# Eight-core transformer layer: projection jobs in four pieces beside attention, and other waits for two loads

### What does this kernel compute?

```python
def reference(x, ...):
    xn = layernorm(x)
    q, k, v = (split_heads(xn @ W.T + b) for ...)        # 16 heads of 64
    q, k = rope(q, k)
    s = softmax(q @ k.T / 8) @ v                         # over 4096 keys
    s = merge_heads(s) @ Wo.T + bo
    xa   = act_qdq(xn)                                   # scale from the global maximum
    up   = act_qdq(xa @ lpbq_dequant(w_up).T)            # 3072 rows, blocks of 32, 4 bits
    gate = act_qdq(xa @ lpbq_dequant(w_gate).T)
    gate = act_qdq(gate * fixed_qdq_u16(sigmoid(gate)))
    o    = act_qdq(gate * up)
    return x + s * silu(o @ lpbq_dequant(w_down).T)
```

### Which lines change?

Each A job is cut into four pieces of two matmuls. The pieces and the T jobs form one list, which is spread over the 416 steps, so a step has one or two entries; the bank is released to ScalarE after the fourth piece, and the waits stand ahead of the first. The first two weight copies of ScalarE stand ahead of its wait for the last rotary unit. Five weight tiles instead of three are scaled during the key and query units, and the steps after it do less. The load of `wo_sb` is issued ahead of the last stores of the quantized output, and `yb` lies in another place, so that the first combine no longer waits for the last normalization.

```diff
--- before.py
+++ after.py
@@ -181,7 +181,7 @@
     s_sb = [at(f"s_sb{i}", [128, D], BF16, o0 + 40960 + i * 2048) for i in range(2)]
     xres = [at(f"xres{i}", [128, D], BF16, o0 + 45056 + i * 2048) for i in range(2)]
     gsl = [at(f"gsl{i}", [128, D], F32, o0 + 49152 + i * 4096) for i in range(2)]
-    yb = [at(f"yb{i}", [128, D], F32, o0 + 57344 + i * 4096) for i in range(2)]
+    yb = [at(f"yb{i}", [128, D], F32, o3 + 24576 + i * 4096) for i in range(2)]
 
     ps = lambda n: nc.alloc_psum_tensor(n, [128, 1024], F32).ap()
     P0, P1, P2, P3 = ps("P0"), ps("P1"), ps("P2"), ps("P3")
@@ -243,8 +243,12 @@
     job_no = {job: i for i, job in enumerate(jobs)}
     J0 = job_no["A", 4 * START - 1] + 1
     NST = MIX * NK
-    job_step = {i: (i - J0) * NST // (NJ - J0) for i in range(J0, NJ)}
-    job_of = {st: i for i, st in job_step.items()}
+
+    pieces = [(i, p) for i in range(J0, NJ) for p in range(4 if jobs[i][0] == "A" else 1)]
+    piece_step = {ip: n * NST // len(pieces) for n, ip in enumerate(pieces)}
+    pieces_of = {st: [ip for ip in pieces if piece_step[ip] == st] for st in range(NST)}
+    job_step = {i: piece_step[i, 3 if jobs[i][0] == "A" else 0] for i in range(J0, NJ)}
+    jobs_of = {st: [i for i in range(J0, NJ) if job_step[i] == st] for st in range(-4, NST + 4)}
     step_of_T = {q: job_step.get(job_no["T", q], -1) for q in range(NQ_W)}
 
 
@@ -446,6 +450,9 @@
                 store_t2(t)
                 if t + 4 < NP:
                     load_t1_up(t + 4)
+            if ci == NBLK:
+                sp.wait_ge(S_("pv_done"), NBLK)
+                sp.dma_start(wo_sb, woT.rearrange("(c p) e -> p c e", p=128)).then_inc(S_("wo_in"), 16)
             for t in OUT.get(ci, ()):
                 if t == 0:
                     max_and_spread(sp, "m5", 1, 3)
@@ -463,8 +470,6 @@
                     load_t2(t + 4)
 
 
-        sp.wait_ge(S_("pv_done"), NBLK)
-        sp.dma_start(wo_sb, woT.rearrange("(c p) e -> p c e", p=128)).then_inc(S_("wo_in"), 16)
         for k in range(4):
             sp.wait_ge(S_(f"o_out{k}"), 16 * NP // 4)
         load_group(1)
@@ -639,10 +644,11 @@
                 norms(u - 3)
 
 
-        def job(i):
+        def job(i, part=None):
             kind, n = jobs[i]
             bank = job_bank(i)
-            if i >= 2:
+            cs = range(ND) if part is None or kind == "T" else range(2 * part, 2 * part + 2)
+            if i >= 2 and cs[0] == 0:
                 pe.wait_ge(S_("job_copied"), i - 1)
             if kind == "T":
                 pe.wait_ge(S_("dq_back"), n + 1)
@@ -651,11 +657,13 @@
                                      wdq[n % 3][:, c * 128:(c + 1) * 128], ident)
             else:
                 k, a = divmod(n, 4)
-                pe.wait_ge(S_("job_copied"), job_no["T", place["g", k]] + 1)
-                for c in range(ND):
+                if cs[0] == 0:
+                    pe.wait_ge(S_("job_copied"), job_no["T", place["g", k]] + 1)
+                for c in cs:
                     m = pe.matmul(bank, wT[k % 3][:, c, :], x_q[:, c, a * 512:(a + 1) * 512],
                                   start=(c == 0), stop=(c == ND - 1))
-            m.then_inc(S_("job_pe"), 1)
+            if cs[-1] == ND - 1:
+                m.then_inc(S_("job_pe"), 1)
 
         pe.wait_ge(S_("xq_made"), 48)
         for i in range(J0):
@@ -693,9 +701,11 @@
             if g + 2 < NG:
                 pair_ready(g + 2)
                 scores(g + 2)
+            first = j == 0 and ci >= 1 or g == NST - 1
+            if first:
+                for ip in pieces_of.get(g, ()):
+                    job(*ip)
             if j == 0 and ci >= 1:
-                if g in job_of:
-                    job(job_of[g])
                 if ci < MIX:
                     pe.wait_ge(S_("o_copied"), ci)
                 elif ci <= MIX + 1:
@@ -709,8 +719,9 @@
                           start=(j == 0), stop=(j == NK - 1))
             if j == NK - 1:
                 m.then_inc(S_("pv_done"), 1)
-            if g in job_of and not (j == 0 and ci >= 1):
-                job(job_of[g])
+            if not first:
+                for ip in pieces_of.get(g, ()):
+                    job(*ip)
 
 
         for it in range(NM + 1):
@@ -832,11 +843,12 @@
 
         act.wait_ge(S_("xq_made"), 48)
         square(NU - 2)
+        job_copy(0)
+        job_copy(1)
         act.wait_ge(S_("rope_add"), NU)
         for k in range(3):
             act.wait_ge(S_(f"k_shift{k}"), 64 * NU // 3)
-        for i in range(3):
-            job_copy(i)
+        job_copy(2)
         square(NU - 1)
         for i in range(3, J0):
             job_copy(i)
@@ -852,8 +864,8 @@
                 act.activation(pt[j % 4], (P0, P1)[j % 2], AF.Exp, bias=scbc[:, 8 + pp:9 + pp],
                                scale=0.125)._wait_ge(S_("score_pe"), g + 1) \
                     .then_inc(S_("exp_done"), 1)
-                if g - 2 in job_of:
-                    job_copy(job_of[g - 2])
+                for i in jobs_of.get(g - 2, ()):
+                    job_copy(i)
                 if g in tanh_at:
                     t = tanh_at[g]
                     act.wait_ge(S_("gate_q"), t + 1)
@@ -1051,6 +1063,10 @@
         dve.wait_ge(S_("tab_in"), 16 * 4)
         rope_cos(0)
         XQ0 = 8
+        early = [(op, q) for q in range(5) for op in (dq_step, dq_scale, dq_back) if q < 3 or op != dq_back]
+        early_at = {}
+        for n, op_q in enumerate(early):
+            early_at.setdefault(XQ0 + 16 + n * 21 // len(early), []).append(op_q)
         for u in range(NU):
             m = u - XQ0
             mine = 0 <= m < 16
@@ -1072,9 +1088,8 @@
             if u == 3:
                 xs_scale()
 
-            if NU - 24 <= u < NU - 4 and u % 2 == 0:
-                q, k = divmod((u - NU + 24) // 2, 3)
-                (dq_step, dq_scale, dq_back)[k](q)
+            for op, q in early_at.get(u, ()):
+                op(q)
         norm_red(NGR - 1)
         dve.tensor_reduce(nkq[0:16, 12:13].unsqueeze(2), nkq[0:16, 0:8].unsqueeze(1), AX.X, ALU.max) \
             ._wait_ge(S_("norm_red"), NGR).then_inc(S_("bound_dve"), 1)
@@ -1093,9 +1108,9 @@
         for n in range(4 * START):
             gu_max(n)
             if n % 3 == 0:
-                if q > 3:
+                if q > 4:
                     dq_step(q)
-                dq_scale(q)
+                    dq_scale(q)
                 dq_back(q)
                 q += 1
             if n == 7:
@@ -1122,9 +1137,9 @@
         rcp_at = {tile_behind(ci) + 1: ci for ci in range(MIX - 1)}
         for g in range(NST + 3):
             ci, j = divmod(g, NK)
-            i = job_of.get(g - 3)
-            if i is not None and jobs[i][0] == "A":
-                gu_max(jobs[i][1])
+            for i in jobs_of.get(g - 3, ()):
+                if jobs[i][0] == "A":
+                    gu_max(jobs[i][1])
             if q < NQ_W and step_of_T[q] <= g + 9:
                 if q in rcp_at:
                     norm_rcp(rcp_at[q])
@@ -1259,7 +1274,6 @@
         def combine(i):
             if i == 0:
                 dve.wait_ge(S_("bo_in"), 16)
-                dve.wait_ge(S_("norm_mul"), 2 * NBLK)
             dve.wait_ge(S_("wo_pe"), i + 1)
             dve.tensor_tensor(s_sb[i % 2], (P0, P1)[i % 2], bias_bc, ALU.add).then_inc(S_("s_copied"), 1)
             dve.wait_ge(S_("silu_done"), i + 1)
```

### What did one profiled run look like?

How to read it: one execution, slowest core, us unless ns; L and a number is a source line. 1 busy time by engine, 2 the same in 40 slices (tenths; PEclk the granted TensorE clock), 3 DMA queues, 4 the chain that set the end, 5 groups by cost and what they waited for, 6 DMA issues and landing times.

```text
span 2015.7 us, 27857 instructions; the slowest of 8 cores (1990.6 to 2015.7 us)
## 1 busy us (share of the span) xinstructions
PE 1850.4 (92%) x8864; PEld 664.0 (33%) x8864; DVE 1206.0 (60%) x1539; ACT 1484.2 (74%) x1661; POOL 235.2 (12%) x320
## 2 busy tenths in 40 slices
PE   6998999699999999999999877679999999989998
PEld 3443333233333333333333211112222222234443
DVE  5773876545655656555554588886688664332223
ACT  6753555378888888878888999999999999930000
POOL 0000000001111111111111111120121112120000
PEclk9999999999999999999999999999999999999999
DMA  7865455743435434443334477868999979993231
GB/s 191 214 171 130 127 141 149 199 170 116 123 123 188 129 111 138 157 136 126 117 119 147 133 234 234 274 227 271 309 318 314 334 236 275 274 297 103 95 115 68
DMA packets 178289, 369.70 MB, mean 183 GB/s; under 512 B 53988, under 2 KB 78564, under 8 KB 176100
## 3 DMA queue, kind: packets, MB, share of 16 engines
q1 hardware_dynamic: 159204, 313.12, 49.6%
q0 software_dynamic: 18944, 54.81, 10.0%
HBM read 208.20 MB, written 146.93 MB: 176 GB/s over the span
## 4 chain that ended last, share of the span: by engine, by line
PE 58%; DMA 19%; ACT 11%; DVE 7%; issue 4%; SPq 1%; POOL 0%; DVEq 0%; ACTq 0%; POOLq 0%
PE P L656 16%; DMA t_scr<-gtmp 8%; PE P L616 8%; ACT pt L852 7%; PE P L727 7%; PE P L706 7%; PE P L672 6%; DMA gin<-t_scr 5%; PE P L708 4%; PE P L594 4%; PE P L744 3%; ACT gtmp L860 2%; DVE gtmp L1193 2%; PE P L650 1%; PE P L629 1%
## 5 line engine op out<-in xcount | busy, mean ns | idle before, releaser
L852 ACT ACTIVATE pt<-P,scbc 128x1024 bf16<-128x1024 f32 x1024 | 1073.8, 1285 | 3.8 <-PE P L674 3.8
L672 PE MATMUL P<-ktq 64*128 64x512 bf16 x1024 | 388.2, 379 | 105.0 <-ACT pt L852 63.4
L706 PE MATMUL P<-pt,vpair 128*128 128x512 bf16 x1024 | 399.6, 390 | 8.1 <-DVE ev L1120 7.6
L674 PE MATMUL P<-ktq 64*128 64x512 bf16 x1024 | 396.7, 388 | 0.0
L708 PE MATMUL P<-pt,vpair 128*128 128x512 bf16 x1024 | 389.1, 380 | 0.0
L656 PE MATMUL P<-x_q,wT 128*128 128x512 bf16 x1536 | 366.6, 383 | 5.0 <-ACT wT L825 4.4
L1089 DVE TENSOR_REDUCE amx<-eb 128x1 f32<-128x512 f32 x192 | 130.4, 683 | 283.8 <-ACT eb L831 283.7
L672 PEld LDWEIGHTS P<-ktq 64*128 64x128 bf16 x1024 | 94.6, 92 | 544.7 <-issue 538.4
L831 ACT ACTIVATE eb<-P 128x512 f32<-128x512 f32 x192 | 114.6, 598 | 137.5 <-PE P L656 130.0
L656 PEld LDWEIGHTS P<-x_q,wT 128*128 128x128 bf16 x1536 | 150.5, 99 | 189.5 <-issue 13.9
L706 PEld LDWEIGHTS P<-pt,vpair 128*128 128x128 bf16 x1024 | 97.9, 96 | 241.0 <-issue 240.3
(11 more groups left out here) (106 smaller groups left out, 1868.1 us busy)
## 6 DMA issues: line engine op xcount, KB each, us to landing
gin<-t_scr SPq DMA_DIRECT2D x96, 512.0 KB, 9.8
up_scr<-eb SPq DMA_DIRECT2D x96, 256.0 KB, 2.9
gate_scr<-eb SPq DMA_DIRECT2D x96, 256.0 KB, 2.8
gin<-gate_scr SPq DMA_DIRECT2D x48, 512.0 KB, 5.5
t_scr<-gout SPq DMA_DIRECT2D x48, 512.0 KB, 3.7
gout<-up_scr SPq DMA_DIRECT2D x48, 512.0 KB, 11.0
t_scr<-gtmp SPq DMA_DIRECT2D x48, 512.0 KB, 8.2
v_scr<-vst SPq DMA_DIRECT2D x32, 384.0 KB, 3.8
```

The costliest lines, as they stand in the source:

```text
L672: pe.matmul(sc[:, 0:QB], b[0:64, j * 128:(j + 1) * 128], b[0:64, q0:q0 + QB], start=True, stop=True, tile_position=(0, 0))
L674: pe.matmul(sc[:, QB:2 * QB], b[64:128, j * 128:(j + 1) * 128], b[64:128, q0:q0 + QB], start=True, stop=True, tile_position=(64, 0)).then_ ...
L706: pe.matmul(acc[:, 0:QB], vb[:, j, 0:128], pt[j % 4][:, 0:QB], start=(j == 0), stop=(j == NK - 1))
L852: act.activation(pt[j % 4], (P0, P1)[j % 2], AF.Exp, bias=scbc[:, 8 + pp:9 + pp], scale=0.125)._wait_ge(S_("score_pe"), g + 1) \
```

### How fast was the old version?

| what | value |
|---|---|
| median of 3 runs | 2026.65 us (2025.93 to 2137.79) |
| profiled execution, its own time | 2016.75 us |
| span of its slowest core | 2015.7 us |
| spans of all cores | 1990.6 to 2015.7 us |
| busy PE / ACT / DVE / POOL | 92% / 74% / 60% / 12% |
| exp (L852) | 1024 of 1285 ns, 1073.8 us |
| job matmuls (L656) | 1536 of 383 ns, 366.6 us |
| copies of A jobs (L831) | 192 of 598 ns, 114.6 us |

### What happened to the run time?

Run time went down by 0.6%.

| what | before | after |
|---|---|---|
| median of 5 runs | 2027.29 us | 2015.63 us |
| ratio of the times | | 0.994, 95% interval 0.9923 to 0.9958 |
| profiled execution, its own time | 2016.75 us | 2015.21 us |
| span of its slowest core | 2015.7 us (core 2) | 2014.2 us (core 4) |

The account below looks back on a forecast made before the run. The prediction took TensorE to set the pace in all three places the change acts. Gains of 1 us in the mix, 4 at attention's start and 4.6 at the end, about 9.6 us, gave 2017 us, between 2007 and 2031.

Parts of the forecast that it names:

- The stage where attention and the up and gate projections share TensorE (the mix): In the mix, cutting the jobs removes no matmul and only evens out what a step holds; 1 us of gain.
- The bound: In the mix, all the cut can win is TensorE's idle time, 4.3 + 5.3 = 9.5 us.
- the block change: In the mix, where the accumulator's copy is awaited: two pieces instead of a whole job now fill the gap.
- The start of attention: Ahead of the mix: earlier weight copies and fewer scalings and reductions in VectorE's series start attention 4 us earlier.
- the 3 us of the forecast: Ahead of the mix: with weight copies ahead of the last rotary unit's wait, jobs start about 3 us earlier.
- later jobs also wait for stores: Ahead of attention: later jobs wait for their stores to land, which the removed scalings and reduction do not shorten.
- The end: At the output projection: its weights land before the first down projection ends, so its 4.6 us wait goes.
- the 5 us of the forecast: At the end: the load of the output projection's weights is issued about 5 us earlier.
- The way to a slower kernel: A piece behind a T job waits for the copy two jobs back: 67 places at 0.6 us, 40 us, for 2057.
- That an earlier start passes through the stage between: Between the mix and the end, ScalarE sets the stage, and an earlier start passes through it.

### Why was the prediction right, and which term of its sum was not?

The prediction gave 2017 us against 2015.63 measured, and a fall of 9.6 us against one of 11.7 (8.5 to 15.6 by its interval). The main cause of the fall is that TensorE stands still less at the 12 changes of attention blocks in the stage that it shares with the up and gate projections: cutting each projection job into four pieces shortened that stage by 5.3 us. The prediction named three gains in three stages, and there are three. Put into the kernel before one at a time, the pieces gave 6.1 us, the earlier weight copies and scalings 3.4 and the earlier load of the output projection's weights 4.2, and all together 13.1 us beside them; each is known to 2 or 3 us, and within that they add up. That the sum came within 2 us is in part luck: with 5.3 us for its mis-sized term it would have given 2012.8 us.

- **The stage where attention and the up and gate projections share TensorE (the mix): mis-sized, 1 us predicted, 5.3 measured** (709.4 to 704.1 us with the pieces alone). It is the largest term. The bound held: the prediction put TensorE's idle time there, 9.5 us, as the most that could be won. The step that failed was the block change, where TensorE waits until VectorE has copied the accumulator out: the prediction took it that two pieces now fill this wait where a whole job did, and so gave it nearly nothing. The runs showed two things in its place. First, the wait holds pieces of two steps, four in eight of the 12 changes, as much as a whole job; and in four changes where before only eight short transposes stood in it there are two or three pieces beside them. Second, VectorE does its work in order, and before, in three changes, it was still at the scaling of a weight tile when the accumulator was ready, so that its copy started up to 3.1 us behind the block's last value matmul, not 0.55, and not even a whole job filled that; with the pieces one of the three copies came on time, which nobody had planned. Over their work, the steps at the changes took 7.5 us in the kernel before and 2.9 with the pieces alone. With whole jobs kept, and only the copy put ahead of that scaling, the mix took 704.6 us (3.3 us at the changes). With the whole change but the pieces of a block's first step moved behind its value matmuls, which halves what fills the wait, it took 710.2 us (8.0 us). So the gain of the pieces is what they do at the block changes; the other steps gave about 1 us at most, and whether their evenness did that is not shown.
- **The start of attention: right, 4 us predicted, 4.0 measured** with only two weight copies put ahead of ScalarE's wait for the last rotary unit and more weight tiles scaled early (45.4 to 41.4 us from the end of the projections to the first exp). In the total it gave 3.4 us, only just clear of noise (0.2 to 6.5). The jobs started 3.2 us earlier, against the 3 us of the forecast. The prediction held back some gain because later jobs also wait for stores, and that held: before attention the copy of a job waited 3.7 us for a store from its buffer before and 7.2 us after, on the mean of eight cores.
- **The end: right in size, 4.6 us predicted, 4.2 measured** (2.2 to 6.5) with the load of the output projection's weights issued earlier and the first combine freed of the last normalization (TensorE recorded no wait for that combine in the kernel before). The load was issued 3.1 us earlier against the last exp on the mean of eight cores (10.1 us behind it instead of 13.2), not the 5 us of the forecast. The predicted number was the wait of one core, while the total is set by whichever core is last, so the near match is in part luck; the wait was 1.7 to 4.6 us on three of the four later cores before, and with this part alone it is left on no core. The sum also left out what follows such a wait: behind the 4.58 us the granted clock was 0.5 for 3.4 us, and the first 16 matmuls took 5.30 us, 1.7 more than the 3.62 after. In the whole change up to 3.2 us of the wait remain on single cores.
- **The way to a slower kernel** was that a piece behind a group of transposes waits for the copy of the job two back, 40 us in all. On the slowest core TensorE recorded 0.3 us of such waits in the whole mix.
- **That an earlier start passes through the stage between** held: from the last job matmul to the last exp it took 660.8 us before and 661.5 and 660.7 in two executions after. Behind it there is one wait that differs from execution to execution: the last accumulator's copy stands behind VectorE's quantization, which waits for loads. It held the down projection for up to 5.2 us on single cores before and up to 14.3 and 7.6 in the two executions after. Whether an earlier arrival makes it longer is open; the three parts add up within noise, so it did not eat the gain.

On the order of VectorE's work, the Trainium skill says the same in the page "DVE: scalar operands, raw-bit mode, write accounting and state across instructions", section "5. Flops that outlive an instruction": its queue is one in-order queue. The trace agrees: in one block change before, the last value matmul was issued at 881.02 us and the copy started at 884.13, as the scaling issued at 882.99 (1.23 us) ended.

What stays open: with whole jobs and only the accumulator's copy put first the total fell by 9.3 us (6.1 to 12.8 by its interval), more than the 4.8 us of its mix; its trace shows no other stage that became shorter.

### What carries over to other kernels?

When an in-order engine both hands a buffer back to the bounding engine and does work that has time, look in its timeline at what stands ahead of the hand-back: a line with no wait in its bracket may have come late, and its start held against the end of its input says by how much. Putting the hand-back first, here a change in the order of two statements, shortened the mix by 4.8 us, where a new schedule of the jobs gave 5.3. A reorder that fills a wait is sized by what really stands in it, on both sides of the boundary. And when a change has several parts in several stages, take stage times over all cores, not the span of one trace: here the spans showed 1.5 us of a gain of 11.7.

### What did the runs show that was not expected?

In every pair of neighbouring cores (0 and 1, 2 and 3, and so on) one ends well behind the other: in 20 executions of the kernel before by 18.7 us on the mean (2.0 to 25.9). Which of the two it is changes between executions; in the profiled ones it is cores 1, 2, 4 and 7 before and 0, 2, 4 and 6 after. Of the 21 us between the four later and the four earlier cores of before some 9 us are there at the end of the projections (356.5 against 347.7 us). All cores run the same program on equal amounts of data, and the metric is set by the later ones, so a gain can sit on one core of a pair. Why one of a pair is later is open.

The page "HBM Reference" of the Trainium skill, section "Specifications (TRN2)", says that the two cores of a pair share the bandwidth of one memory domain. That fits with the pairs seen here, but no run shows it to be the cause.
